# An eight-core hybrid block: first loads in two parts and three sets of rows, and a second attention with one maximum and one subtraction a unit, late rotation on GpSimd and new orders

## The edit

Opening: x and the attention weights are loaded in two parts each, in turn; rows are handled in sets of two, one and two tiles; normalizing of the first set comes ahead of the low part of the bias; the mask and the small tables are issued from ScalarE's queue later; the transposes of q and k wait for q and k alone and not for v. Second attention: one maximum and one subtraction over both banks in place of two each; for the late tiles the product with cos and both sums of the rotation go to GpSimd; the first exponential and the first silu are called once on a small tile to bring their tables in; VectorE, ScalarE, GpSimd and TensorE get new orders, written out unit by unit, with the last sum, output and residuals moved beside the first expert steps. The diff, cut:

```diff
@@ -330,7 +330,8 @@
 class AttentionA:
 
 
-    SETS = ((0, 3), (3, TILES))
+    SETS = ((0, 2), (2, 3), (3, TILES))
+    LOADS = ((0, 2), (2, TILES))
...
@@ -396,9 +404,9 @@
     def sp_load(self):
         sp, io = self.nc.sync, self.io
         x_view = io["x"].rearrange("(t p) d -> p t d", p=P)
-        for n, (a, b) in enumerate(self.SETS):
+        for n, (a, b) in enumerate(self.LOADS):
             sp.dma_start(self.keep["x"][:, a:b, :], x_view[:, a:b, :]).then_inc(self.x_in[n], 16)
-        sp.dma_start(self.wa[:], io["wa"]).then_inc(self.wa_in, 16)
+            sp.dma_start(self.wa[:, n], io["wa"][:, n]).then_inc(self.wa_in[n], 16)
 
     def sp_move_meta(self):
 
...
@@ -411,7 +419,12 @@
         act, io = self.nc.scalar, self.io
         act.dma_start(self.ba_st[:], io["ba"]).then_inc(self.ba_in, 16)
         act.dma_start(self.keep["ident"][:], io["ident"]).then_inc(self.ident_in, 16)
-        act.dma_start(self.mask_st[:], io["mask_a"]).then_inc(self.mask_in, 16)
+
+    def act_load_mask(self):
+        self.nc.scalar.dma_start(self.mask_st[:], self.io["mask_a"]).then_inc(self.mask_in, 16)
+
+    def act_load_small(self):
+        act, io = self.nc.scalar, self.io
         act.dma_start(self.wr_st[:], io["wr"]).then_inc(self.small_in, 16)
         act.dma_start(self.temp[:], io["temp"]).then_inc(self.small_in, 16)
         act.dma_start(self.keep["earlier"][:], io["earlier"]).then_inc(self.small_in, 16)
...
@@ -468,13 +481,14 @@
             act.wait_ge(self.qk_ready, i)
         else:
             act.wait_ge(self.k_zero, 1)
-        act.copy(self.q_nat[:], qkv_ps[:, :, 0:HW])
+        act.copy(self.q_nat[:], qkv_ps[:, :, 0:HW]).then_inc(self.q_saved, 1)
         for s in range(2):
 
             out = self.k_exp[:].rearrange("p c h j -> p c (h j)")[:, s * PAIRS // 2:(s + 1) * PAIRS // 2]
             for h in range(2):
                 src = qkv_ps[:, s, HW:2 * HW].rearrange("p (c h d) -> p c h d", h=2, d=HD)[:, :, h]
-                act.copy(out[:, :, h * (GROUP + HD):h * (GROUP + HD) + HD], src)
+                ins = act.copy(out[:, :, h * (GROUP + HD):h * (GROUP + HD) + HD], src)
+        ins.then_inc(self.k_saved, 1)
         if i >= RING:
 
             act.wait_ge(self.o_ready, i - RING + 1)
...
@@ -542,11 +556,12 @@
 
     def dve_transpose_qk(self, i):
         dve = self.nc.vector
-        dve.wait_ge(self.qkv_saved, i + 1)
+        dve.wait_ge(self.q_saved, i + 1)
         if i >= 1:
 
             dve.wait_ge(self.s_ready, i)
         dve.transpose(self.qT[:], self.q_nat[:].rearrange("p s (c d) -> p (s c) d", d=GROUP))
+        dve.wait_ge(self.k_saved, i + 1)
         dve.transpose(self.kT[:].rearrange("p c h j -> p (c h) j"),
                       self.k_exp[:].rearrange("p c h j -> p (c h) j")).then_inc(self.qk_ready, 1)
 
...
@@ -599,19 +614,23 @@
 
         pe.wait_ge(self.xn_ready, n + 1)
         for c in range(DC):
-            if n:
-
-                pe.wait_ge(self.xt_saved, (n - 1) * DC + c + 1)
+            if n == 1:
+
+                pe.wait_ge(self.xt_saved, c + 1)
             for j in range(a, b):
-                ins = pe.transpose(self.misc_ps[c][:, (j - a) * P:(j - a + 1) * P], self.xn[:, j, c * P:(c + 1) * P],
+                ins = pe.transpose(self.xt_ps(n, c)[:, (j - a) * P:(j - a + 1) * P], self.xn[:, j, c * P:(c + 1) * P],
                                    self.keep["ident"][:])
             ins.then_inc(self.xt_ready, 1)
 
     def pe_project(self, i, s):
         pe = self.nc.tensor
-        if i == 1 and s == 0:
-
-            pe.wait_ge(self.xt_saved, len(self.SETS) * DC)
+        if i == 0:
+
+            pe.wait_ge(self.wa_in[s], 16)
+        if i <= 2 and s == 0:
+
+            pe.wait_ge(self.xt_saved, (i + 1) * DC)
+        if i == 2 and s == 0:
             pe.wait_ge(self.pad_set, 1)
         if i >= 2 and s == 0:
 
...
@@ -645,6 +664,7 @@
         pe = self.nc.tensor
         if half == 0:
             pe.wait_ge(self.pT_ready, i + 1)
+            pe.wait_ge(self.qkv_saved, i + 1)
             if i >= 2:
 
                 pe.wait_ge(self.y_ready, i - 1)
...
@@ -1024,6 +1044,8 @@
 
             dve.wait_ge(self.v_done, i - 1)
         dve.tensor_tensor(self.qkv[s][:], self.qkv_ps(i), self.bias[:], ALU.add).then_inc(self.qkv_saved, 1)
+        if i in LATE:
+            return
         dve.wait_ge(self.qkv_saved, i + 1)
         cos = self.rope[:, i, 0, :].unsqueeze(1).to_broadcast([P, heads, HD])
         dve.tensor_tensor(self.by_cos[s][:].rearrange("p (h d) -> p h d", d=HD),
@@ -1046,6 +1068,19 @@
         for m in range(2):
             ins = pool.tensor_copy(self.v[:, i, m::2, m * HD:(m + 1) * HD], v[:, m::2])
         ins.then_inc(self.v_done, 1)
+
+    def pool_rotate(self, i):
+
+        pool, s, heads = self.nc.gpsimd, i % 2, self.QK // HD
+        cos = self.rope[:, i, 0, :].unsqueeze(1).to_broadcast([P, heads, HD])
+        pool.tensor_tensor(self.by_cos[s][:].rearrange("p (h d) -> p h d", d=HD),
+                           self.qkv[s][:, 0:self.QK].rearrange("p (h d) -> p h d", d=HD), cos, ALU.mult).then_inc(self.cos_done, 1)
+        pool.wait_ge(self.cos_done, i + 1)
+        pool.wait_ge(self.sin_done, i + 1)
+        pool.wait_ge(self.lo_done, i)
+        pool.tensor_tensor(self.q[:, i, :], self.by_cos[s][:, 0:D], self.by_sin[s][:, 0:D], ALU.add)
+        pool.tensor_tensor(self.k_rot[:].rearrange("p h d -> p (h d)"), self.by_cos[s][:, D:self.QK], self.by_sin[s][:, D:self.QK],
+                           ALU.add).then_inc(self.rot_done, 1)
 
     def dve_rotate(self, i):
         dve, s = self.nc.vector, i % 2
...
@@ -1197,10 +1233,19 @@
             act.wait_ge(self.o_ready, u - 1)
         act.copy(self.probsT[u % 2][0:KEYS], self.pT_ps[0:KEYS, :].rearrange("p (n t) -> p n t", t=P)).then_inc(self.pT_saved, 1)
 
+    def act_first_exp(self):
+
+        act, eps = self.nc.scalar, self.keep["eps"]
+        act.activation(self.warm[:, 0:1], eps[:, 0:1], ACT.Exp)
+
+    def act_first_silu(self):
+        act, eps = self.nc.scalar, self.keep["eps"]
+        act.activation(self.warm[:, 1:2], eps[:, 0:1], ACT.Silu)
+
     def act_exps(self, u):
         act, s = self.nc.scalar, u % self.RING
 
-        act.wait_ge(self.shift_ready, u * self.M + self.M)
+        act.wait_ge(self.shift_ready, u + 1)
         act.activation(self.probs[s][:], self.probs[s][:], ACT.Exp, scale=1.0 / math.sqrt(HD)).then_inc(self.e_ready, 1)
 
     def act_meta(self, j):
...
@@ -1226,22 +1271,23 @@
 
     def dve_max(self, u):
         dve = self.nc.vector
-        for m in range(self.M):
-            dve.wait_ge(self.s_ready, u * self.M + m + 1)
-            sc = self.s_ps[:, m, 0:CHUNKS * KEYS].rearrange("p (c k) -> p c k", k=KEYS)
-            dve.tensor_reduce(self.neg_max[:, self.blocks(m)], sc, AX.X, ALU.max, negate=True).then_inc(self.max_ready, 1)
+        dve.wait_ge(self.s_ready, (u + 1) * self.M)
+        dve.tensor_reduce(self.per_chunk(), self.scores(), AX.X, ALU.max, negate=True).then_inc(self.max_ready, 1)
+
+    def per_chunk(self):
+        return self.neg_max[:].rearrange("p (m c) -> p m c", m=self.M)
+
+    def scores(self):
+        return self.s_ps[:, :, 0:CHUNKS * KEYS].rearrange("p m (c k) -> p m c k", k=KEYS)
 
     def dve_subtract(self, u):
         dve, s = self.nc.vector, u % self.RING
         if u >= self.RING:
 
             dve.wait_ge(self.pT_ready, u - self.RING + 1)
-        for m in range(self.M):
-            dve.wait_ge(self.max_ready, u * self.M + m + 1)
-            sc = self.s_ps[:, m, 0:CHUNKS * KEYS].rearrange("p (c k) -> p c k", k=KEYS)
-            dve.tensor_tensor(self.probs[s][:, self.blocks(m), :], sc,
-                              self.neg_max[:, self.blocks(m)].unsqueeze(2).to_broadcast([P, CHUNKS, KEYS]),
-                              ALU.add).then_inc(self.shift_ready, 1)
+        dve.wait_ge(self.max_ready, u + 1)
+        dve.tensor_tensor(self.probs[s][:].rearrange("p (m c) k -> p m c k", m=self.M), self.scores(),
+                          self.per_chunk().unsqueeze(3).to_broadcast([P, self.M, CHUNKS, KEYS]), ALU.add).then_inc(self.shift_ready, 1)
 
     def dve_sum(self, u):
         dve, s = self.nc.vector, u % self.RING
...
@@ -1298,7 +1344,7 @@
         for m in range(M):
             if u >= 1:
 
-                pe.wait_ge(self.shift_ready, (u - 1) * M + m + 1)
+                pe.wait_ge(self.shift_ready, u)
             pe.matmul(self.s_ps[:, m, 0:CHUNKS * KEYS], self.keep["ident_bf"][:], mask, start=True, stop=False)
 
         pe.wait_ge(self.qT_saved, u + 1)
@@ -1311,13 +1357,18 @@
                 if c == CHUNKS - 1:
                     ins.then_inc(self.s_ready, 1)
 
-    def pe_transpose_p(self, u, zeros=0):
+    def pe_spin_p(self, u):
+
+        if u >= 1:
+
+            self.nc.tensor.wait_ge(self.pT_saved, u)
+        spin(self.nc.tensor, self.keep, self.pT_ps[:, 0:512], 2)
+
+    def pe_transpose_p(self, u):
         pe, s = self.nc.tensor, u % self.RING
         if u >= 1:
 
```

(313 more changed lines are left out.)

## The program it belongs to

```python
def attn_a(x):          # groups of 32 rows, 16 heads of 16, causal
    q, k, v = heads(x @ Wq.T + bq), heads(x @ Wk.T + bk), heads(x @ Wv.T + bv)
    q, k, v = shift(q, -16), shift(k, -16), shift(v, -16)    # heads 8 to 15 only
    attn = softmax(where(causal, -1e9, qg @ kg.T / 4))
    return shift(attn @ vg, 16)

def attn_b(x):          # 16 heads, 4 KV heads, window 64, 16 meta rows
    q, k = apply_rope(x @ Wq + bq), apply_rope(k_of(x @ Wkv + bkv))
    return softmax(where(causal & (window | meta), q @ k.T / 4, -inf)) @ v @ Wo + bo

def ffn(x):             # 8 experts, FF 256, low-rank terms on two of them
    w = router_weights(x, Wr, temperature)
    return sum(w[e] * ((silu(x @ Wg[e]) * (x @ Wu[e])) @ Wd[e]) for e in experts)

x = x + attn_a(layernorm(x)); x = x + ffn(layernorm(x))
x = x + attn_b(layernorm(x)); x = x + ffn(layernorm(x))
```

## Where the time went without the edit

| what | value |
|---|---|
| time, median of 3 runs | 282.98 us (282.44 to 283.51) |
| profiled execution, its own time | 280.64 us |
| span of its slowest core | 278.8 us (all cores 271.9 to 278.8) |
| PE busy over the span | 256.9 us (92%) |
| VectorE / ScalarE / GpSimd busy | 184.8 / 116.4 / 78.9 us |
| stretch 0 to 12 us: PE / VectorE busy, granted clock | 10.46 / 5.63 us, 1.00 |
| stretch 154 to 184 us: PE / VectorE / ScalarE / GpSimd busy | 25.32 / 22.16 / 14.94 / 14.60 us |
| granted clock of that stretch | 0.83 |

### One profiled run, no edit

One profiled execution on the slowest core, in us unless ns is written; L12 is line 12 of the kernel. 1 busy time (PEld: TensorE's weight loads), 2 busy tenths in 40 slices (PEclk: granted clock), 3 DMA queues, 4 the chain that ended last, 5 costly groups with the idle time before them and its releaser, 6 DMA issues. The chain is left out here.

```text
span 278.8 us, 7245 instructions; the slowest of 8 cores (271.9 to 278.8 us)
## 1 busy us (share of the span) xinstructions
PE 256.9 (92%) x2858; PEld 221.3 (79%) x2858; DVE 184.8 (66%) x477; ACT 116.4 (42%) x277; POOL 78.9 (28%) x119
## 2 busy tenths in 40 slices
PE   8999888979999999999998697988889999999993
PEld 3565656869999999999996456766779999999993
DVE  3536556686786677876658959678378667755653
ACT  3235440623445633433465437454523343333330
POOL 0504654251545700104442456455201000000000
PEclk9999997999999999999999959899999999999999
DMA  6892632051000020000030000100000000000001
GB/s 165 241 344 91 128 113 81 2 151 61 0 4 0 4 84 2 0 4 1 0 78 0 0 2 20 40 2 0 2 1 2 1 2 0 21 19 2 1 0 41
DMA packets 8730, 11.93 MB, mean 43 GB/s; under 512 B 1446, under 2 KB 4823, under 8 KB 8696
## 3 DMA queue, kind: packets, MB, share of 16 engines
q1 hardware_dynamic: 7932, 11.24, 13.9%
q10 hardware_dynamic: 764, 0.23, 0.6%
HBM read 10.00 MB, written 0.52 MB: 38 GB/s over the span
## 5 line engine op out<-in xcount | busy, mean ns | idle before, releaser
L837 ACT CAST f_mid_hi<-f_mid 128x256 fp32r<-128x256 f32 (+1 forms) x64 | 27.1, 423 | 65.2 <-DVE f_mid L847 61.3
L847 DVE TENSOR_TENSOR f_mid<-f_up,f_silu 128x256 f32<-128x256 f32 (+1 forms) x64 | 28.4, 444 | 28.1 <-ACT f_silu L829 21.2
L775 PE MATMUL f_out<-w_hi,f_mid_hi 128*128 128x256 f32 x144 | 41.3, 287 | 4.5 <-DVE f_mid_lo L853 4.2
L867 DVE SCALAR_TENSOR_TENSOR x<-f_out,w_fin,x 128x256 f32<-128x256 f32 x72 | 34.0, 481 | 15.4 <-PE f_out L775 13.0
L731 POOL TENSOR_TENSOR w_lo<-stage,w_hi 128x512 fp32r<-128x512 f32 x24 | 32.3, 1368 | 31.7 <-ACT w_hi L726 31.7
L775 PE MATMUL f_out<-w_lo,f_mid_hi 128*128 128x256 f32 x144 | 40.5, 281 | 0.0
L775 PE MATMUL f_out<-w_hi,f_mid_lo 128*128 128x256 f32 x144 | 40.4, 280 | 0.0
L829 ACT ACTIVATE f_silu<-f_gate 128x256 f32<-128x256 f32 (+1 forms) x64 | 25.6, 400 | 28.4 <-PE f_gate L775 28.2
L775 PEld LDWEIGHTS f_out<-w_hi,f_mid_hi 128*128 128x128 f32 x144 | 27.0, 188 | 6.1 <-issue 4.0
L853 DVE TENSOR_TENSOR f_mid_lo<-f_mid,f_mid_hi 128x256 fp32r<-128x256 f32 (+1 forms) x64 | 28.6, 446 | 1.6 <-ACT f_mid_hi L837 0.5
L775 PEld LDWEIGHTS f_out<-w_hi,f_mid_lo 128*128 128x128 f32 x144 | 27.1, 188 | 0.0
(11 more groups left out here) (189 smaller groups left out, 606.7 us busy)
## 6 DMA issues: line engine op xcount, KB each, us to landing
stage<-in_pieces SPq DMA_DIRECT2D x24, 256.0 KB, 6.8
aa_wa<-in_wa SPq DMA_DIRECT2D x1, 768.0 KB, 9.0
out<-x SPq DMA_DIRECT2D x4, 128.0 KB, 1.7
x<-in_x SPq DMA_DIRECT2D x1, 384.0 KB, 4.7
lowA<-in_lowA SPq DMA_DIRECT2D x1, 384.0 KB, 11.4
lowB<-in_lowB SPq DMA_DIRECT2D x1, 384.0 KB, 13.9
pb_w<-in_wb SPq DMA_DIRECT2D x1, 384.0 KB, 3.8
at_vw<-pb_v SPq DMA_DIRECT2D x4, 96.0 KB, 2.4
```

The costliest lines, as they stand in the source:

```text
L775: ins = pe.matmul(out_ap, a, b, start=(n == 1), stop=(n == 3 * len(pairs)))
L837: act.copy(f.mid_hi[s % MIDS][:, cols], f.mid[s % 2][:, cols]).then_inc(f.hi_done, 1)
L847: dve.tensor_tensor(f.mid[s % 2][:, cols], f.up_ps[s % 2][:, cols], f.silu[s % 2][:, cols], ALU.mult).then_inc(f.mid_done, 1)
L867: ins = dve.scalar_tensor_tensor(xs, f.out_ps[half][:, k, :], w, xs, ALU.mult, ALU.add)
```

## On the chip

The kernel now needs 2.7% less time.

The changed kernel took 274.25 us (median of 4 runs, 273.27 to 275.91) against 282.71 us of the kernel before beside it (281.19 to 283.51). The ratio is 0.9726, 95% interval 0.9679 to 0.9773: faster by 2.7%.

What follows compares the result with a forecast made beforehand. TensorE was taken to wait in two places for a chain through VectorE, ScalarE and GpSimd. Opening 1.8 plus second attention 5, about 7 us off 282.98, less some tenths, gave 276.5 us, range 272.0 to 281.0.

Steps and rivals of the forecast that it cites:

- The opening (loads, statistics and first projections): Beginning of the kernel: smaller first set shortens load, statistics and normalizing, and q's transpose starts earlier; 1.8 us.
- later tiles hang on the same chain: Beginning of the kernel: reason given for counting 1.8 us, with a few tenths on later tiles.
- One-step maximum and subtraction: Second attention, VectorE: one maximum of 1.07 us replaces two of 615 ns; about 0.15 us a unit and step, 2 in all.
- some tenths: Second attention: loss expected because scores of the next unit wait for a whole subtraction; taken off the gain of about 7 us.
- Rotation of the late tiles on GpSimd: Second attention: product (1.9 us in two) and sums (about 1.5) leave VectorE for the mostly idle GpSimd.
- feared cost: Second attention: late keys about 1.5 us later each; in the 285.0 us case normalizing delayed too, 1 to 2 us; slower 0.06.
- The table load: Second attention, ScalarE: a load of 1.28 us goes behind other work.
- The clock: Second attention, TensorE: six zeros and the new order may avoid the fall after a 1.74 us wait; 1 to 3 us.
- VectorE's idle time: Second attention: VectorE waits 7.8 us for scores in sixteen maxima; 5 us taken from this and the work it sheds.

## Afterwards

### Why the prediction was right in direction and too small

Forecast were 276.5 us (272.0 to 281.0) and a gain of about 6.5 us. The kernel went from 282.71 to 274.25 us, a gain of 8.5. The four executions of before in that comparison were on the long side: 33 others took 281.3 us on average, 6.9 more than the 274.4 of the changed kernel. So how far the forecast fell short is in part the draw.

**Main cause.** The new order of the second attention takes TensorE's waits away: at full clock 8.3 us of them became 4.0 across the eight units (from the second attention's first mask product to the next experts' first gate product), and on the cores where such waits had let its granted clock fall to the lower level, the fall went with them. Putting just two of the reordered pieces back (the splits of q for units 5 and 7 behind other work of ScalarE and GpSimd) made the units take 49.1 to 49.5 us in place of 42.3 on every core (2.6 us of new waits, the rest low clock) and the kernel 279.89 us, 0.993 of before in place of 0.973. With the whole second attention changed and the old opening, the ratio was 0.979; with the opening alone, 0.9986 (interval across 1).

**The account.** The mean span of all cores fell from 275.9 us (272 spans) to 270.05 (32 spans), by 5.9. At full clock the units give 2.5 (44.84 to 42.31) and the stretch from there to the end 1.9 (81.4 to 79.5). Low clock in the units cost 1.7 us on average over 16 profiled cores with the old second attention (46.52 less 44.84; 4.5 to 4.6 on five of them) and nothing on the 40 cores with the changed one and its zeros. The opening gives 0.7 +- 0.7. These are 6.8 against 5.9: the clock's 1.7 rests on 16 cores, and with the opening alone the mean span fell by only 0.45. The slowest core sets the time, and it is more often one that fell: its mean went from 279.4 to 272.5, by 6.9.

**The opening (loads, statistics and first projections) was taken as 1.8 us.** Mis-sized. The steps are as told: the first projection starts 1.9 us sooner and the first transpose of q 2.0. But the first attention's first scores gain 1.2 and the first expert product 0.7 +- 0.7. That "later tiles hang on the same chain" doesn't hold for all of it: the second part of x landed behind half of the weights, and VectorE waited 1.03 us for it. The clock falls in the first attention on most cores and spreads the arrival there over 5.5 us with the old opening (48.5 to 54.0) and over 8 us with the new (46.5 to 54.5). The clock was low there for 7.8 us a core with the new opening (56 cores) and 5.8 with the old (24), but for 4.7 to 10.2 among kernels with the same new opening, so whether it makes these falls longer isn't settled.

**One-step maximum and subtraction were taken as about 2 us in all.** Wrong. With two steps again the units take the same 42.3 us, and 0.3 us is lost behind them. The two short instructions already overlap, so eight maxima keep VectorE busy for 8.7 us in place of 9.2, 0.06 us a unit and not 0.15; and VectorE isn't what the units wait for then. The one step also makes TensorE's next mask product wait for the whole subtraction, where it had been free to write the first bank; that was taken as some tenths and costs nothing that the units show.

**Rotation of the late tiles on GpSimd** was counted by the 3 us it takes from VectorE. It is worth 0.6 us: 42.9 with it back on VectorE. Its feared cost, later keys and a delayed normalizing, didn't show: no wait of TensorE for the late keys or probabilities from GpSimd is left in the trace, though the second late tile's keys came from GpSimd 1.1 us later, counted from the first mask product.

**The table load** was right in kind and named at the wrong call. The one ahead of the exponential gives nothing, the one ahead of the first silu gives 1.1 us. The prediction didn't look at the start of the next experts at all, behind which 1.9 us were gained. About 1.1 of them is output products of the third tile that the new order makes sooner, so that they count in the units; what is really saved there is a wait of TensorE of 1.0 us for VectorE. Without the early silu call ScalarE's table load puts a wait of 1.1 us back.

**The clock** was to give 1 to 3 us by six zeros and the new order. The size held (1.7 on average); neither of the two means does it alone. With two waits of the old order filled with zeros, seven of eight cores still fell, for a shorter time, and the gain was 0.5%. In the new order without zeros two of eight fell. Both together had none on 40 cores. The zeros cost 0.8 us at full clock.

**What was missed** is the piece that the new order hangs on most: the early splits of q. The trace before had them in view, as 8.0 us in which GpSimd waited for ScalarE's split and 2.3 in which TensorE waited for GpSimd's (core 0, 148 to 194 us; the line gives us, times, longest):

```profile
POOL at_q_parts L1163 <- ACT at_q_parts L1181: 8.0, 3, 4.6
```

The sum went by VectorE's idle time instead. Putting the splits back late loses 7 us of the units, more than the change gained there, so it tells what the new order would lose and not what the early splits alone would give the old one. That has no run.

### What to carry to other kernels

List what TensorE itself waits for in the stage, and move the small steps that feed it (here the split of q, 0.4 us on ScalarE and 0.9 on GpSimd for a unit) ahead of long ones in the orders of the engines that make them; here that was worth more than shorter work on a busy engine. A wait that TensorE can't be spared may be worth filling with zeros: they cost 0.8 us here, and a fall of the clock 1.35 to 4.6 on a core that has one; but zeros don't stand in for a better order. Read every core: with eight cores the unluckiest one sets the time, and only the distance between its stretch and that of a core at full clock parts the clock from the schedule. And look at what work lies on either side of a mark before comparing stretches: here 1.1 us of output products had crossed it.

### What the runs showed that was not expected

- The same program with the same waits falls to the lower clock on some cores and not on others: in the old order 44.83 us across the units on one core and 49.41 on another of one execution. With a wait of 2.35 us and one of 0.74 to 1.08 us right after it, all eight fell; on two of them the transposes between the waits ran slow already (0.91 and 0.99 us in place of 0.66).
- The distance across the units at full clock repeats to 0.03 us over cores and kernels. A change of 0.6 us that drowns in the time of the kernel (its runs spread over 2.6 us) is read there from one profile.
- A fall can cost more than the waits ahead of it: new waits of 2.6 us in sum made the units longer by 7. Each microsecond at the lower level cost 0.4 to 0.5 us, in either order: 1.35 us for 3.4, 2.6 to 2.9 for 6.8, 4.6 for 10.2.
